# An LSTM solved by sweeps: load order, a written-out first sweep, and one change of h for both channel halves

## The edit

- Loads: SyncE's queue now brings x's first block, the o,g half of Wx for k = 0, its i,f half for k = 0, and Wh for k = 0; ScalarE's queue brings b, x's second block, and the halves of Wx and Wh for k = 1. A partition of `x_rows` now holds two consecutive rows of x, and the transposes write their columns with a stride.
- Both blocks of x are transposed ahead of the first products, then 12 matmuls on zeros follow. Sweep 0 (and the first product of sweep 1) is written out on VectorE, with the low part of Wx and the rounding of Wh at chosen places.
- The squares of x are replaced by the maximum of |x|, on VectorE; the squares of Wh move to the end on ScalarE. `low_H`, `x_low`, `wh_half` and `wh_low` are made at other turns, `wh_low` in four pieces.
- From sweep 6 to 11 one instruction makes the change of h for both channel halves, once both h exist, and TensorE then goes target by target, with both k for each gate.
- At the end, the sums of squares on TensorE are split by transposes of y.

```diff
--- before.py
+++ after.py
@@ -50,6 +50,8 @@
 REST = {1: (1, 0, (G, O)), 2: (1, 0, (I, F)), 3: (0, 1, (G, O)), 4: (0, 1, (I, F)), 7: (1, 1, (G, O)), 8: (1, 1, (I, F))}
 
 ORDER = [G, O, I, F]
+
+WARM = 12
 BANK_ENDS = (O, F)
 
 LOW_FROM = 4
@@ -124,7 +126,7 @@
     h0_rest = sb("h0_rest", [P, C])
     h0_twice = sb("h0_twice", [P, C])
     yT = [sb(f"yT{c}", [P, T]) for c in range(C)]
-    square_of = [sb(f"square_of{n}", [P, size], BF16) for n, size in enumerate(BLOCKS * [KD * W] + 4 * [2 * HID])]
+    square_of = [sb(f"square_of{n}", [P, 2 * HID], BF16) for n in range(4)]
     error = [sb(f"error{c}", [P, T]) for c in range(C)]
     squares = sb("squares", [P, 9])
     squares_weights = sb("squares_weights", [P, 9])
@@ -186,7 +188,8 @@
     sent_summed = sem("sent_summed")
     error_made = sem("error_made")
     squared = sem("squared")
-    inputs_squared = sem("inputs_squared")
+    wh_squared = sem("wh_squared")
+    x_most_found = sem("x_most_found")
     squares_found = sem("squares_found")
 
     class SweepSems:
@@ -267,8 +270,8 @@
         pe.wait_ge(x_in[b], 16)
         for k in range(KD):
             for r in range(ROWS_B):
-                at = k * W + r * P
-                mm = nc.tensor.transpose(XT_BANK[b][:, at:at + P], x_rows[:, b * ROWS_B + r, k * P:(k + 1) * P],
+
+                mm = nc.tensor.transpose(XT_BANK[b][:, k * W + r:(k + 1) * W:ROWS_B], x_rows[:, b * ROWS_B + r, k * P:(k + 1) * P],
                                          ident[:, :])
         mm.then_inc(xT_made, 1)
 
@@ -305,7 +308,7 @@
     def pe_window(pe, m, b):
         w = wh_half if m == SWEEPS - 2 else wh_round
         if b == 0 and m == LOW_FIRST[0]:
-            pe.wait_ge(wh_low_made, C)
+            pe.wait_ge(wh_low_made, 2 * C)
         if b == 0 and m == SWEEPS - 2:
             pe.wait_ge(wh_half_made, 1)
         if m == min(REST):
@@ -314,6 +317,18 @@
             pe.wait_ge(x_low_made, BLOCKS)
         pe_rest_of_x(pe, b, m)
         pe_low(pe, b, m)
+        if m >= CHEAP:
+
+            pe.wait_ge(main.delta_made[b][C - 1], m + 1)
+            for target in range(C):
+                pe.wait_ge(main.gate_done[b][target], gates_by(m + 1))
+                for g in ORDER:
+                    for k in range(C):
+                        mm = nc.tensor.matmul(z_of(b, target, g), gate_w(w, k, g, target), sent(m, k, before(b)),
+                                              start=False, stop=True, skip_group_check=True)
+                    if g in BANK_ENDS:
+                        mm.then_inc(main.z_ready[b][target], 1)
+            return
         for k in range(C):
             if m == 0 and b == 0:
                 pe.wait_ge(wh_round_made[k], 1)
@@ -341,12 +356,11 @@
                                   stop=i == len(blocks) - 1, skip_group_check=True)
         mm.then_inc(squared, 1)
 
-    def pe_change_squares(pe):
+    def pe_change_squares(pe, n, sweeps):
 
         pe.wait_ge(main.gate_done[1][0], gates_by(SWEEPS))
-        for n, sweeps in enumerate((range(LOW_TO + 1, SWEEPS - 2), [SWEEPS - 2])):
-            pe_gram(n, n == 0, [sent(m, c, slice(2 + r * P, 2 + (r + 1) * P)) for m in sweeps for c in range(C)
-                                for r in range(ROWS)])
+        pe_gram(n, n == 0, [sent(m, c, slice(2 + r * P, 2 + (r + 1) * P)) for m in sweeps for c in range(C)
+                            for r in range(ROWS)])
 
     def pe_wx_squares(pe):
 
@@ -414,19 +428,12 @@
         nc.scalar.activation((tanh_16 if cheap else tanh_cell)[c][:, span(b)], cell[c][:, span(b)], ACT.Tanh,
                              scale=0.5 if by_tanh else 1.0).then_inc(s.tanh_done[b][c], 1)
 
-    def act_squares(act, n, of):
-
-        nc.scalar.activation(square_of[n][:, :], of, ACT.Square,
-                             accum_out=squares[:, 3 + n:4 + n]).then_inc(inputs_squared, 1)
-
     def act_wh_squares(act, n):
+
         k, half = divmod(n, 2)
         act.wait_ge(wh_in[k], 16)
-        act_squares(act, BLOCKS + n, wh[:, k, half * 2 * HID:(half + 1) * 2 * HID])
-
-    def act_x_squares(act, b):
-        act.wait_ge(xT_copied, b + 1)
-        act_squares(act, b, xT[b][:, :, :].rearrange("p k t -> p (k t)"))
+        nc.scalar.activation(square_of[n][:, :], wh[:, k, half * 2 * HID:(half + 1) * 2 * HID], ACT.Square,
+                             accum_out=squares[:, 3 + BLOCKS + n:4 + BLOCKS + n]).then_inc(wh_squared, 1)
 
     def act_y(act, s, b):
         act.wait_ge(s.y_summed, C * (b + 1))
@@ -506,14 +513,22 @@
             nc.vector.scalar_tensor_tensor(out=sent(m, c, t), in0=H_int[:, m, c, t], scalar=1.0 / FINE,
                                            in1=H_int[:, m - 1, c, t], op0=ALU.mult,
                                            op1=ALU.subtract).then_inc(done, 1)
-        elif m == CHEAP:
-            nc.vector.scalar_tensor_tensor(out=sent(m, c, t), in0=H_int[:, m - 1, c, t], scalar=-1.0 / FINE,
-                                           in1=H_of(m, c, t), op0=ALU.mult, op1=ALU.add).then_inc(done, 1)
+
+    def dve_both_deltas(dve, m, b):
+
+        done = main.delta_made[b][C - 1]
+        t = own(b)
+        both = slice(0, C)
+        for c in range(C):
+            dve.wait_ge(main.H_made[b][c], m + 1)
+        if m == CHEAP:
+            nc.vector.scalar_tensor_tensor(out=sent(m, both, t), in0=H_int[:, m - 1, both, t], scalar=-1.0 / FINE,
+                                           in1=H_of(m, both, t), op0=ALU.mult, op1=ALU.add).then_inc(done, 1)
         elif m == BY_TANH:
-            nc.vector.scalar_tensor_tensor(out=sent(m, c, t), in0=H_of(m, c, t), scalar=0.5 * H_UP,
-                                           in1=H_of(m - 1, c, t), op0=ALU.mult, op1=ALU.subtract).then_inc(done, 1)
+            nc.vector.scalar_tensor_tensor(out=sent(m, both, t), in0=H_of(m, both, t), scalar=0.5 * H_UP,
+                                           in1=H_of(m - 1, both, t), op0=ALU.mult, op1=ALU.subtract).then_inc(done, 1)
         else:
-            nc.vector.tensor_tensor(out=sent(m, c, t), in0=H_of(m, c, t), in1=H_of(m - 1, c, t),
+            nc.vector.tensor_tensor(out=sent(m, both, t), in0=H_of(m, both, t), in1=H_of(m - 1, both, t),
                                     op=ALU.subtract).then_inc(done, 1)
 
     def dve_wx_high(dve, half, k):
@@ -521,6 +536,12 @@
         columns = slice(half * 2 * HID, (half + 1) * 2 * HID)
         nc.vector.tensor_scalar(out=wx_parts[0][:, k, columns], in0=wx[:, k, columns], scalar1=PART_UP, scalar2=None,
                                 op0=ALU.mult).then_inc(wx_high_made[half], 1)
+
+    def dve_x_most(dve, b):
+
+        dve.wait_ge(xT_copied, b + 1)
+        nc.vector.tensor_reduce(squares[:, 3 + b:4 + b], xT[b][:, :, :].rearrange("p k t -> p (k t)"), axis=AX.X,
+                                op=ALU.max, apply_absolute_value=True).then_inc(x_most_found, 1)
 
     def dve_wx_low(dve, k):
         for half in range(2):
@@ -542,10 +563,11 @@
         nc.vector.tensor_scalar(out=wh_round[:, k, :], in0=wh[:, k, :], scalar1=FP16_MOST, scalar2=-FP16_MOST,
                                 op0=ALU.min, op1=ALU.max).then_inc(wh_round_made[k], 1)
 
-    def dve_wh_low(dve, k):
+    def dve_wh_low(dve, k, half):
+        columns = slice(half * 2 * HID, (half + 1) * 2 * HID)
         dve.wait_ge(wh_half_made, 1)
-        nc.vector.scalar_tensor_tensor(out=wh_low[:, k, :], in0=wh[:, k, :], scalar=0.5 * UP, in1=wh_half[:, k, :],
-                                       op0=ALU.mult, op1=ALU.subtract).then_inc(wh_low_made, 1)
+        nc.vector.scalar_tensor_tensor(out=wh_low[:, k, columns], in0=wh[:, k, columns], scalar=0.5 * UP,
+                                       in1=wh_half[:, k, columns], op0=ALU.mult, op1=ALU.subtract).then_inc(wh_low_made, 1)
 
     def dve_low_change(dve, b, c):
         t = own(b)
@@ -582,7 +604,8 @@
 
     def dve_squares_weighed(dve):
         dve.wait_ge(weights_made, 9)
-        dve.wait_ge(inputs_squared, BLOCKS + 4)
+        dve.wait_ge(wh_squared, 4)
+        dve.wait_ge(x_most_found, BLOCKS)
         dve.wait_ge(squares_found, 1)
         nc.vector.tensor_tensor(out=worst_unit[:, EXTRA:EXTRA + 9], in0=squares[:, :],
                                 in1=squares_weights[:, :], op=ALU.mult).then_inc(main.worst_found, 1)
@@ -634,7 +657,7 @@
     def load_x(eng, b):
         r0 = b * ROWS_B
         eng.dma_start(x_rows[:, r0:r0 + ROWS_B, :],
-                      x[b * W:(b + 1) * W, :].rearrange("(r p) d -> p r d", p=P)).then_inc(x_in[b], 16)
+                      x[b * W:(b + 1) * W, :].rearrange("(p r) d -> p r d", p=P)).then_inc(x_in[b], 16)
 
     def load_wh(eng, k):
         eng.dma_start(wh[:, k, :], Wh[k * P:(k + 1) * P, :]).then_inc(wh_in[k], 16)
@@ -643,8 +666,8 @@
         @block.sync
         def _(sp):
             load_x(sp, 0)
-            for k in range(KD):
-                load_wx(sp, IF, k)
+            load_wx(sp, OG, 0)
+            load_wx(sp, IF, 0)
             load_wh(sp, 0)
```

(111 more changed lines are left out.)

## What the kernel has to compute

```python
# x: (8, 512, 256), h0: (8, 256), Wx, Wh: (256, 1024), b: (1024,)
xW = einsum('ntd,dg->ntg', x, Wx) + b
def step(carry, xw_t):
    prev_h, prev_c = carry
    a = xw_t + prev_h @ Wh
    i, f, o = sigmoid(a[:, :256]), sigmoid(a[:, 256:512]), sigmoid(a[:, 512:768])
    g = tanh(a[:, 768:])
    next_c = f * prev_c + i * g
    next_h = o * tanh(next_c)
    return (next_h, next_c), next_h
hs = scan(step, (h0, zeros), xW)      # over the 512 steps
out = x + hs
```

## Where the time went without the edit

| | |
|---|---|
| time of the kernel before | 116.33 us, median of 3 (115.86 to 116.7) |
| profiled execution, its own time | 117.38 us |
| its span, slowest core (all cores) | 115.5 us (112.7 to 115.5) |
| VectorE (DVE) busy | 100.1 us, 87% |
| ScalarE (ACT) busy | 88.9 us, 77% |
| TensorE (PE) busy | 86.9 us, 75% |
| chain that ended last, by engine | DVE 49%, ACT 19%, PE 11%, issue 10%, DMA 8% |
| granted TensorE clock, mean of the core | 0.985 |

### Profiler output for the unedited kernel

The page is one execution under the profiler, slowest core; times in us unless marked ns, Lnnn a source line. Parts: engine busy times, 40 slices in busy tenths (PEclk is TensorE's granted clock), DMA queues, the critical chain, the costliest instruction groups (busy, mean ns, idle before and its releaser), DMA issues.

```text
span 115.5 us, 1993 instructions; the slowest of 8 cores (112.7 to 115.5 us)
## 1 busy us (share of the span) xinstructions
PE 86.9 (75%) x658; PEld 63.2 (55%) x658; DVE 100.1 (87%) x246; ACT 88.9 (77%) x224; POOL 4.5 (4%) x29
## 2 busy tenths in 40 slices
PE   5700999748997793999888888986689887659940
PEld 1300746525775662777666666775467764445730
DVE  0571248999989999999999999999999999998992
ACT  0660398569799987999997888886688999999520
POOL 7000250000000000000000000000000000000000
PEclk9999999997699999999999999999999999999999
DMA  2799200000000000000000000000000000000031
GB/s 68 140 279 317 105 0 0 0 0 9 3 0 0 0 0 0 6 0 0 0 0 0 6 3 0 0 0 0 3 6 0 0 0 0 0 6 0 0 123 62
DMA packets 2266, 3.27 MB, mean 28 GB/s; under 512 B 456, under 2 KB 1488, under 8 KB 2256
## 3 DMA queue, kind: packets, MB, share of 16 engines
q1 hardware_dynamic: 1536, 1.84, 6.3%
q10 hardware_dynamic: 720, 1.32, 3.1%
HBM read 2.63 MB, written 0.52 MB: 27 GB/s over the span
## 4 chain that ended last, share of the span: by engine, by line
DVE 49%; ACT 19%; PE 11%; issue 10%; DMA 8%; ACTq 1%; DVEq 0%
DVE cell L475 16%; DMA wx<-Wx 8%; DVE product L463 7%; ACT gates L393 5%; DVE H_int L487 5%; PE Z L883 5%; DVE H L491 4%; ACT gates L390 4%; ACT tanh_cell L414 3%; PE Z L278 3%; ACT forget L409 3%; DVE delta L516 3%; ACT gates L396 2%; DVE wx_low L528 2%; PE Z L291 2%
## 5 line engine op out<-in xcount | busy, mean ns | idle before, releaser
L278 PE MATMUL Z<-delta,wh_round 128*128 128x256 f16 x352 | 47.0, 278 | 13.9 <-DVE delta L503 4.1
L278 PEld LDWEIGHTS Z<-delta,wh_round 128*128 128x128 f16 x352 | 32.5, 99 | 26.4 <-DVE delta L503 7.2
L390 ACT ACTIVATE gates<-Z 128x256 f32<-128x256 f32 (+1 forms) x52 | 20.1, 386 | 9.1 <-PE Z L883 4.9
L463 DVE TENSOR_TENSOR product<-gates 128x256 f16<-128x256 f16 (+1 forms) x40 | 13.6, 341 | 4.7 <-ACT gates L396 4.3
L396 ACT ACTIVATE gates<-Z 128x512 f16<-128x512 f32 x24 | 14.6, 607 | 1.3 <-PE Z L883 1.2
L475 DVE TENSOR_TENSOR_SCAN cell<-gates,cell,product 128x256 f32<-128x256 f16 (+1 forms) x20 | 14.9, 747 | 0.1
L414 ACT ACTIVATE tanh_cell<-cell 128x256 f32<-128x256 f32 x28 | 11.7, 419 | 3.7 <-DVE cell L475 3.3
L475 DVE TENSOR_TENSOR_SCAN cell<-gates,product 128x256 f32<-128x256 f16 (+1 forms) x20 | 13.7, 685 | 0.1
L399 ACT ACTIVATE gates<-Z 128x768 f32<-128x768 f32 x16 | 13.0, 811 | 0.0
L414 ACT ACTIVATE tanh<-cell 128x256 f16<-128x256 f32 x24 | 10.2, 424 | 3.2 <-DVE cell L475 2.8
L883 PE MATMUL Z<-x_high,wx_high 128*128 128x256 f16 x32 | 7.4, 417 | 6.5 <-DVE wx_high L522 6.5
(11 more groups left out here) (90 smaller groups left out, 121.6 us busy)
## 6 DMA issues: line engine op xcount, KB each, us to landing
wx<-Wx SPq DMA_DIRECT2D x2, 256.0 KB, 7.1
wx<-Wx ACTq DMA_DIRECT2D x2, 256.0 KB, 7.9
wh<-Wh SPq DMA_DIRECT2D x1, 512.0 KB, 9.5
wh<-Wh ACTq DMA_DIRECT2D x1, 512.0 KB, 10.8
x_rows<-x SPq DMA_DIRECT2D x1, 256.0 KB, 3.0
x_rows<-x ACTq DMA_DIRECT2D x1, 256.0 KB, 9.9
out<-y_rows SPq DMA_DIRECT2D x1, 256.0 KB, 2.8
out<-y_rows SPq DMA_DIRECT2D x2, 128.0 KB, 1.8
```

The source lines that it names most:

```text
L278: mm = nc.tensor.matmul(z_of(b, target, g), gate_w(w, k, g, target), moved, start=False, stop=True, skip_group_check=True)
L390: nc.scalar.activation(gate_of(tiles, b, c, G), z_of(b, c, G), ACT.Tanh, scale=DOWN).then_inc(s.gate_done[b][c], 1)
L463: nc.vector.tensor_tensor(out=made, in0=gate_of(tiles, b, c, I), in1=gate_of(tiles, b, c, G), op=ALU.mult).then_inc(s.product_made[b][c], 1)
```

## Forecast, written ahead of the run

The prediction took VectorE to set the pace from sweep 6 on, with no slack in the chain through TensorE and the gates. 116.3 + 7.8 - 0.7 - 2.3 - 0.5 = 120.6 us, range 116.5 to 123.5.

## On the chip

Run time went up by 6.7%.

The changed kernel took 124.43 us (median of 10), the kernel before 116.58 us in the same rounds: ratio 1.067, 95% interval 1.063 to 1.072, slower. The forecast of a slower kernel held, but 120.6 us with a range up to 123.5 us was too low.

The account below looks back on a forecast made before the run.

Parts of the forecast that it names:

- Main cause: Sweeps 6 to 11: the joint change of h lengthens a chain without slack, to about 3.95 us per window from 3.3.
- eight matmuls instead of four ahead of a target's gates: TensorE, sweeps 6 to 11: all eight matmuls of the first target precede its gates, 0.4 us later per window.
- Its size: Sweeps 6 to 11: twelve longer windows give +7.8 us, less 0.7 us for `low_change` instructions falling into the new gaps.
- the later end of the wide instruction: VectorE, sweeps 6 to 11: the joint change ends about 0.27 us later than the 0.40 us instruction it replaces.
- Four instructions for `low_change`: Sweep 9 on VectorE: two of the four `low_change` instructions fall into the new gaps, -0.7 us.
- the clock: Last windows and end of the kernel: the prediction has no term for a falling clock.
- the head: Before sweep 1: faster first products after warming matmuls and sweep 0's order outweigh two added reductions, -2.3 us.
- sweeps 1 to 5: Middle of the kernel: squares moved off ScalarE give -0.5 us.
- The tail: End of the kernel: the moved squares fit beside the output copies, 0 us.
- The rival: Sweeps 6 to 11 stay at 3.3 us per window, leaving only the head's gain, about 113.5 us; faster by over 1%: 0.14.

## Afterwards

### Why the forecast had the right cause and too small a time

**Main cause, predicted and shown.** The joint change of h lengthens the chain change, TensorE, gates, product in sweeps 6 to 11, which had ended just when VectorE came free. TensorE now waits for the change of both channel halves and then has eight matmuls instead of four ahead of a target's gates. The kernel took 124.43 us against 116.58; with this part alone undone it took 116.75 us, and with this part alone put into the kernel before, 124.62 us. The prediction put a window at 3.95 us instead of 3.3; the trace after has 3.94 to 4.00 us in the plain windows.

**Its size, predicted 7.1 us, measured 7.34.** The twelve windows of sweeps 6 to 11 went from 41.3 to 48.66 us on every core with a full clock. Both terms were named: 0.27 us a window for the later end of the wide instruction, 0.38 us (written as 0.4) for eight matmuls instead of four ahead of a target's gates. With the two changes made apart and only TensorE's order kept, a plain window took 3.70 to 3.76 us, between 3.29 to 3.34 with neither and 3.94 to 4.00 with both: 0.41 us for the order and 0.24 for the instruction. So their sum came out almost exactly, with the order a little dearer and the instruction a little cheaper. Four instructions for `low_change` were expected to fill 0.7 us of the new gaps, and 0.5 us came: plain windows grew by 0.65 us, the two in which three of these four instructions lie by 0.37 and 0.43.

**The step that failed: the clock was left out of the sum.** The prediction reckoned the last windows and the end at full clock, that is, it put this term at nothing without a word. In the profile after, the slowest core's granted clock fell to 0.65 and 0.50 in the stretches of 104 to 112 us, to the lower level of 1.2 GHz, after windows in which TensorE was busy for 1.9 of 4 us; in the kernel before, the clock of all cores was 1.00 from 80 to 110 us, with TensorE busy for 7.1 us or more of each ten. The last matmuls of the change took 3.59 us instead of 1.93. Against a core with full clock this cost 0.84 us in the windows and 1.1 us behind them, 2.0 us in all on the core that sets the time. The idle time is the same on every core, but the clock fell on three of the eight and held on five; what decides which, no run here shows. Matmuls of zeros put into the idle gaps of sweep 11, with the early warming ones left out to keep the program's size, held the clock there on all cores: the windows took 48.65 us and the end 9.5 to 9.6 us on each, and the time was 123.96 us against 124.98 with neither the warming ones nor the fillers. That TensorE's idle time lets the clock down is also what the Trainium skill says, page "TensorE: Matmul & The Clock Gate", Part 1: the default state is the throttled one, and activity releases it; the traces agree as far as that goes, at 3.59 us for sixteen matmuls behind idle gaps on the slowest core and 1.93 us behind filled ones, while on five cores the same gaps left the clock at 1.00.

**The second step that failed: the head.** The prediction had 2.3 us from the head and 0.5 from sweeps 1 to 5, 2.8 in all; the third scan of sweep 6 came only 1.9 us earlier (61.2 us against 63.1 in the median core). Of that nothing stands in the head: sweep 1 started at 24.3 us instead of 23.8. The head now holds one more instruction of 1.2 us (half of the low part of Wx), which stood behind this mark before; without it the head would have gained 0.7 us (an estimate). The sweeps up to the third scan of sweep 6 took 36.9 us instead of 39.0: 1.2 of that is the instruction that left them, and some of it the clock, since in the kernel before four cores needed 38.75 to 38.77 us and four others, where it was 0.86 over a stretch of 12 us, 39.3 to 40.1.

Two things took from the head's gain, as the traces read. The weights landed as predicted, the last at 11.4 us on the slowest core, and sixteen products took 1.92 us instead of 3.59. But there the warming matmuls themselves ran at 0.44 us each and kept TensorE until 13.1 us, and over the cores the first scan started 0.6 us later than before (13.9 against 13.3 us, median). And TensorE now idles longer in sweep 0: on the slowest core it was busy for 0.76 us from 16 to 20 us, and from 20 to 22 the granted clock was 0.50. From 12 to 24 us it was 0.72 or 0.86 on six cores, where all eight had 1.00 before; from the first scan to sweep 1 the eight took 10.2 to 10.7 us, the two with a full clock 10.24, so this cost a core up to 0.4 us.

The warming matmuls pay all the same: without them sweep 1 started at 26.0 us instead of 24.3. Removing them was expected to start the first scan 1 us earlier; it did not, since the gates wait for the weights that land last and the products then run at 0.22 us each.

**The tail.** Predicted as 0, it was 9.5 us before and after on cores with a full clock.

**The sum.** -1.9 in the head and the early sweeps, +7.3 in the twelve windows, +2.0 for the clock: 7.4 us of the measured 7.85. The remaining 0.4 us are less than what the first term is uncertain by: four kernels with the new head and its warming matmuls reached the third scan of sweep 6 at 61.2 to 61.7 us in the median core, two with the old one at 62.4 and 63.1, so that this term is 0.7 to 1.9 us. Of the 3.8 us that the forecast of 120.6 us was too low, 2.0 are the clock, 0.9 the head and the early sweeps, 0.2 the windows and 0.3 the start of the sum (116.3 for 116.58).

**The rival.** The strongest way to a faster kernel was that the longer chain would be hidden by ScalarE's freed time, at about 113.5 us. ScalarE waits for TensorE there, so freed time had nothing to fill: ahead of the first gate of a unit it stood idle for 14.8 us in all, 9.1 before, mostly until TensorE was done.

**Given back unseen.** With the changes of h apart and all else of the change kept, the kernel was no faster than before (ratio 1.000), though it reached the third scan of sweep 6 earlier (61.5 us against 63.1 in the median core). In sweep 6 ScalarE makes the second half of `low_H` later than before, and TensorE, in order, holds the products of the change behind it: two windows of 3.95 us instead of 3.3, 1.3 us. It does not show while the joint change makes every window that long. The timeline shows the wait; no run undoes it alone.

### What to carry to other kernels

Joining two instructions of a saturated engine saved little here (0.59 us to the next start, against 0.33 us twice), and it delays everything that could have begun with the first half: before joining, follow the first half's consumer, and count what then stands ahead of the next wait on each engine. Where a balanced loop gets longer by a wait, TensorE idles more, and its clock may fall on some cores; with a time set by the slowest of eight, that belongs into the sum as a term of its own. Padding an idle TensorE held the clock here and gained 1.0 us; with 32 instructions more in the program the clock was held too, but the end came 3 us later.

### What the runs showed of the hardware

- The clock fell near the end on three of eight cores in one execution and not on the others, under the same program and with the same idle time: the windows' stretch was 48.66 us or 49.4 to 49.7 us. With matmuls of zeros in the idle gaps of sweep 11 it fell there on none of the eight cores, in either of two kernels.
- Thirty-two more instructions on TensorE (16 matmuls with their weight loads) made the end about 3 us later on all cores, 4.7 us instead of 1.7 from the start of `again` on the slowest, with six packets instead of five on both instruction queues; with as many instructions as before, it did not. All engines but GpSimd pass over a loop there. The Trainium skill, page "Runtime: NRT & Kernel Launch", section "Instruction fetch mechanics", says that a taken branch whose target lies outside the pages at hand forces a fetch before execution can go on. The extra packet and the 3 us agree with that; which engine waited, no run here shows.
- Twelve matmuls of zeros over 512 columns took 5.27 us on the slowest core, 0.44 us each, and 3.71 us on the quickest; six of the same kind in sweep 11 took 1.46 us, 0.24 each. The real ones behind the twelve ran at 0.12 to 0.15 us each, and without the twelve at 0.22 to 0.26. From the durations, TensorE came up to speed with the twelve, on some cores while they ran; the granted clock reads 1.00 all the while, so in the head it does not tell the level.
